# A fused recurrent layer on one core: token normalisation on ScalarE, and another order of the work on every engine

### Which function is being tuned?

```python
xn = (x - mean(x)) / sqrt(var(x) + 1e-5)
# mixer on rmsnorm(xn)
z, xBC, dt_raw = split(rmsnorm(xn, norm1_w) @ in_proj_w.T)
xBC = silu(causal_conv4(xBC, conv_w) + conv_b)
u, B, C = split(xBC)                 # 256 + 16 + 16
B, C = B / (norm(B) + eps), C / (norm(C) + eps)
dt = softplus(dt_raw + dt_bias)
# per token, head (4) and state (16): a damped rotation of (w, ys)
S = 1 / (1 + dt**2 * A)
w = S * (w - dt * A * ys + dt * B * u);  ys = ys + dt * w;  o = ys . C
h = xn + ((o + D * u) * silu(z)) @ out_proj_w.T
hn = rmsnorm(h, norm2_w)
s = h + (silu(hn @ gate_w.T) * (hn @ up_w.T)) @ down_w.T
# quantised branch on xn
q = round(xn / xs) as int8, xs = max|xn| / 127 per token
g = silu((q @ weight_q.T) * xs * weight_scale + bias)
out = x + s * g
```

### What was edited?

- The tokens of pair k+2 are normalised by ScalarE (scale and bias of one activation per tile) and no longer by VectorE, which computes the eight biases with one small operation.
- z: its first half is projected into W2 ahead of the transposes of the normalised h, its second half into X and Y between the two halves of these transposes. Before, both came late in the stage. The second half of u is now projected among the gate tiles (W0) and up tiles (W2), and its convolution is split around a feed.
- The rounding of the angles stands ahead of the skip and gate of the second sequence, and the sines ahead of the squares of h; the load of ScalarE's table for silu stands between the two groups of squares.
- The eps of the second norm is a 129th column in the squares; the guard of the squared norms of B and C is the bias of the logarithm that reads them.
- The first stage has an order of its own, which normalises pair 1 early and brings it through its projections and its step sizes.
- In the last stage GpSimd computes g * h + x while the feed-forward runs, and VectorE then adds g times the down projection; the quantised branch comes earlier there.
- Nine matmuls on a tile of ones, and two more in the last stage, go to no reader.

```diff
@@ GpSimd
-                TT(hst[:, 1, js], hst[:, 0, js], eps[:, 2, js], ALU.add).then_inc(h_eps, 1)
-                pool.wait_ge(h_eps, 2 * k + b + 1)
-                TT(hst[:, 1, js], hst[:, 1, js], mhalf[:, js], ALU.pow).then_inc(h_rstd, 1)
+                TT(hst[:, 1, js], hst[:, 0, js], mhalf[:, js], ALU.pow).then_inc(h_rstd, 1)
...
+                        if not has_next(k):
+                            TT(res[:, cc], g[:, cc], h[:, cc], ALU.mult).then_inc(sg_done, 1)
+                            pool.wait_ge(sg_done, 2 * k + b + 1)
+                            TT(res[:, cc], res[:, cc], xf[:, cc], ALU.add).then_inc(part_ready, 1)
+                            continue
@@ TensorE
+            def keep_busy(W, n):
+                for _ in range(n):
+                    mm(W, ones[:, 0:P], ones[:], start=True, stop=True)
+
+            pe.wait_ge(ones_set, 1)
+            keep_busy(W0[:, 0:SEQ], 9)
...
+                decays_to_compact(n, W2)
+                project(W1, win[:, DI:DI + P], nxt, u_mm)
+                pe.wait_ge(yg_ready, 4 * k + 4)
+                output_projection(k, par, 1)
+                pe.wait_ge(q_c, n + 1)
+                project(W2, win[:, 0:P], nxt, z_mm)
+                pe.wait_ge(h_ready, 2 * k + 2)
+                normalised_to_features(k, W0[:, 0:SEQ], 0)
+                pe.wait_ge(state, 2 * k + 2)
+                z_last(n, nxt, 0, X[:])
+                z_last(n, nxt, 1, Y[:])
+                normalised_to_features(k, W0[:, SEQ:T], 1)
+                gate_up(k, W0, 0, 0)
+                pe.wait_ge(sz_ready, 3 * n + 1)
+                gate_up(k, W2, 1, 0)
+                pe.wait_ge(sz_ready, 3 * n + 3)
+                quantised_branch(k, par, 0)
+                pe.wait_ge(gsilu, 3 * k + 1)
+                gate_up(k, W0, 0, 1)
+                pe.wait_ge(u_conv, 6 * n + 3)
+                project(W1, win[:, DI + P:2 * DI], nxt, u_mm)
+                pe.wait_ge(ff_ready, 3 * k + 1)
+                gate_up(k, W2, 1, 1)
+                pe.wait_ge(gsilu, 3 * k + 2)
+                gate_up(k, W0, 0, 2)
+                quantised_branch(k, par, 1)
+                pe.wait_ge(ff_ready, 3 * k + 2)
+                gate_up(k, W2, 1, 2)
+                pe.wait_ge(ke_ready, n + 1)
+                pe.wait_ge(g_scaled, NT * (k + 1))
+                keys_to_tokens(n, 0)
+                if has_norm(k):
+                    pe.wait_ge(gsilu, 3 * k + 3)
+                    front_tokens(k + 2, W0)
+                pe.wait_ge(u_ready, 2 * n + 2)
+                u_to_tokens(0, n, nxt, W1)
+                pe.wait_ge(ff_ready, 3 * k + 3)
+                u_to_tokens(1, n, nxt, W2)
+                if has_norm(k):
+                    pe.wait_ge(keT_ready, 2 * n + 1)
+                    front_bc(k + 2, par)
+                    front_dt(k + 2, par)
+                parts_in_place(n)
+                pe.wait_ge(uT_ready, 2 * n + 2)
+                pe.wait_ge(gsilu, 3 * k + 3)
+                down(k, 0)
+                scores(n, 0, 0)
+                down(k, 1)
@@ ScalarE
+            def normalise(m, par):
+                act.wait_ge(xn_ready, NT * m)
+                act.wait_ge(shift, m)
+                for j in range(NT):
+                    A(xn[:, par, j, :], xa[:, j, :], ACT.Identity, bias=st[:, 6, j:j + 1],
+                      scale=st[:, 1, j:j + 1]).then_inc(xn_ready, 1)
...
+                    half_angles(n)
+                    sines(n, True)
                     chunk_decays(n)
+                squares(k, 0)
...
+                act.preload_act_table_set("silu_and_others")
+                squares(k, 1)
+                last_tap(n, 0, nxt)
+                evacuate_hnT(k, W0[:, 0:SEQ], 0)
+                silu_z(n, W2)
+                evacuate_hnT(k, W0[:, SEQ:T], 1)
+                gate(0)
+                silu_z_last(n, 0, X[:])
+                silu_z_last(n, 1, Y[:])
                 if has_norm(k):
+                    normalise(k + 2, par)
+                gate(1)
+                last_tap(n, 1, nxt)
+                scale_quantised(k, par, 0)
+                silu_u(n, nxt, 0)
+                gate(2)
+                scale_quantised(k, par, 1)
+                place_own_queries(n)
+                evacuate_keys(n, 0)
+                silu_u(n, nxt, 1)
+                if has_norm(k):
+                    front_tokens(k + 2, par, W0)
+                evacuate_u(n, 0, W1)
+                evacuate_u(n, 1, W2)
+                if has_norm(k):
+                    front_tap(k + 2)
                     silu_g()
+                    silu_bc(k + 2)
+                    softplus(k + 2)
@@ VectorE
+            def shift_of_tokens(m):
+                dve.wait_ge(rstd, m + 1)
+                reused(dve, xn_ready, NT * m)
+                V.scalar_tensor_tensor(st[:, 6, :], mv[:, :, 0], -1.0, st[:, 1, :], ALU.mult, ALU.mult).then_inc(shift, 1)
...
+                normalise_bc()
+                key_steps()
+                angles()
+                angle_fractions()
+                add_skip(k, par, 1)
+                gate_outputs(k, par, 1)
+                add_mixer(k, par, 0)
+                key_base(W2)
+                query_base(W2)
+                add_mixer(k, par, 1)
+                rms_normalise_h(k, 0)
                 if has_norm(k):
+                    shift_of_tokens(k + 2)
+                keys()
+                rms_normalise_h(k, 1)
+                queries()
+                convolve(n, nxt, 0, W1)
+                feed(0)
+                if has_norm(k):
+                    rms_normalise(k + 2, par)
+                convolve(n, nxt, 1, W1, range(1))
+                feed(1)
+                convolve(n, nxt, 1, W1, range(1, TAPS - 1))
+                feed(2)
```

More of the change, by code:

```diff
@@ L101, in build @@
         mhalf = sb("mhalf", [P, NT])
-        eps = sb("eps", [P, 3, NT])
+        eps = sb("eps", [P, 2, NT])
         turn = sb("turn", [P, 1])
@@ L286, in _ @@
             nc.gpsimd.memset(eps[:, 1, :], 1e-6).then_inc(pool_set, 1)
[L287 removed]
+            nc.gpsimd.memset(hx[:, :, P:], float(np.sqrt(P * 1e-6))).then_inc(pool_set, 1)
+            nc.gpsimd.memset(floor[:], 1e-19).then_inc(pool_set, 1)
             nc.gpsimd.memset(tiny[:], 1e-6).then_inc(pool_set, 1)
@@ L340, in stage @@
                     nc.gpsimd.tensor_scalar(rx[:, :, MID:OWN], rx[:, :, MID:OWN], 0.0, None, ALU.min).then_inc(block_diff, 1)
-                    if has_norm(k):
+                    if has_cur(k) and has_norm(k):
                         norm_factors(k + 2)
@@ L434, in front, with front_dt @@
                 i_.then_inc(bc_mm, 1)
[L435 to L438, removed]
+            def front_dt(m, par):
                 for b in range(BP):
@@ L597, in decays_to_compact, with sum_squares, quantised_to_features @@
                 spread_bc(W, selc, 1)
+            def sum_squares(n):
+                pe.wait_ge(bc_sq, n + 1)
+                mm(Y[:, 0:BCW], row[:, R_ONES, :], bcs[:], start=True, stop=True).then_inc(ss_mm, 1)
+            def quantised_to_features(n):
+                pe.wait_ge(xq_ready, n + 1)
+                pe.wait_ge(ss_ln, 4 * n + 1)
+                for j in range(NT):
+                    i_ = transpose(Yb[:, P * j:P * j + P], xq[:, j, :], identb[:])
+                i_.then_inc(xqT_mm, 1)
@@ new lines, in parts_in_place, with first_stage @@
+            def parts_in_place(n):
+                pe.wait_ge(kc_in, LANES_IN * (n + 1))
+                pe.wait_ge(qd_ready, n + 1)
+                pe.wait_ge(qc_ready, 3 * (n + 1))
+            def first_stage():
+                front_tokens(0, W2)
+                front_bc(0, 0)
+                front_dt(0, 0)
+                project(W1, win[:, DI:DI + P], 0, u_mm)
+                project(W2, win[:, DI + P:2 * DI], 0, u_mm)
+                sum_squares(0)
+                quantised_to_features(0)
+                pe.wait_ge(later_in, LATER)
+                pe.wait_ge(scaled_later, 2)
+                decays_to_compact(0, W0)
+                pe.wait_ge(q_c, 1)
+                project(W0, win[:, 0:P], 0, z_mm)
+                pe.wait_ge(sz_ready, 1)
+                front_tokens(1, W0)
+                pe.wait_ge(xqT_ready, 1)
+                front_bc(1, 1)
+                pe.wait_ge(dt_ready, 1)
+                front_dt(1, 1)
+                for b in range(BP):
+                    z_last(0, 0, b, W0[:, SEQ * b:SEQ * b + SEQ])
+                pe.wait_ge(u_ready, 2)
+                u_to_tokens(0, 0, 0, W1)
+                u_to_tokens(1, 0, 0, W2)
+                pe.wait_ge(bc_conv, 6)
+                pe.wait_ge(ke_ready, 1)
+                keys_to_tokens(0, 0)
+                pe.wait_ge(uT_ready, 1)
+                parts_in_place(0)
+                scores(0, 0, 0)
@@ L599, in stage @@
             def stage(k, par):
                 n, nxt = k + 1, 1 - par
[L601 to L605, removed]
+                has_n = has_next(k)
+                if not has_cur(k):
```

(148 more changed lines are left out.)

358 lines of the change are left out of this document (102 added, 256 removed).

### What does the profiler show before the change?

One profiled execution on the slowest core, in us unless ns is written; L12 is line 12 of the kernel. 1 busy time (PEld: TensorE's weight loads), 2 busy tenths in 40 slices (PEclk: granted clock), 3 DMA queues, 4 the chain that ended last, 5 costly groups with the idle time before them and its releaser, 6 DMA issues.

```text
span 496.1 us, 11978 instructions
## 1 busy us (share of the span) xinstructions
PE 414.3 (83%) x4960; PEld 268.5 (54%) x4960; DVE 392.9 (79%) x659; ACT 304.7 (61%) x557; POOL 254.0 (51%) x236
## 2 busy tenths in 40 slices
PE   0724689699979999799979999799979997989794
PEld 0312367347744586357744676348644774458634
DVE  6789878887889889886989799878988688716422
ACT  2584564777665765777575865677467776560160
POOL 5064243454846367654845486744945452634126
PEclk9955869799997999799988999799979999799798
DMA  4103200310311130310230130311230031203001
GB/s 162 43 8 85 87 3 9 87 43 1 96 44 42 44 89 9 85 44 24 75 79 7 44 88 10 85 44 42 57 85 0 3 93 37 51 1 89 1 1 42
DMA packets 34118, 24.01 MB, mean 48 GB/s; under 512 B 4624, under 2 KB 29584, under 8 KB 34064
## 3 DMA queue, kind: packets, MB, share of 16 engines
q1 hardware_dynamic: 34064, 23.25, 17.9%
HBM read 9.87 MB, written 4.19 MB: 28 GB/s over the span
## 4 chain that ended last, share of the span: by engine, by line
PE 57%; ACT 20%; DVE 14%; issue 4%; POOL 2%; DMA 2%; POOLq 0%; DVEq 0%
PE W L532 20%; PE W L555 9%; PE W L465 6%; PE W L394 5%; PE W L493 4%; ACT u L779 3%; PE W L447 2%; DVE u L1009 2%; ACT L842 2%; ACT L866 2%; DVE xn L944 2%; PE W L423 2%; ACT hn L738 2%; DMA xa<-in_x 2%; ACT ekq L756 2%
## 5 line engine op out<-in xcount | busy, mean ns | idle before, releaser
L532 PE MATMUL W<-hnT,wgu 128*128 128x512 f32 (+1 forms) x192 | 103.2, 694 | 4.6 <-ACT hnT L742 4.5
L394 PE MATMUL W<-xrT,win 128*128 128x512 f32 x128 | 65.4, 626 | 11.8 <-DVE u L980 10.3
L532 PEld LDWEIGHTS W<-hnT,wgu 128*128 128x128 f32 (+1 forms) x192 | 39.6, 215 | 59.0 <-issue 40.4
L980 DVE SCALAR_TENSOR_TENSOR u<-W,col,u 128x1018 f32<-128x1018 f32 (+2 forms) x48 | 60.8, 1278 | 1.5
L877 ACT ACTIVATE sg<-W 128x1024 f32<-128x1024 f32 (+1 forms) x24 | 24.5, 1022 | 43.5 <-PE W L532 43.1
L991 DVE TENSOR_TENSOR gs<-W,row 128x1024 f32<-128x1024 f32 x32 | 39.0, 1218 | 13.5 <-PE W L465 13.5
L555 PEld LDWEIGHTS W<-wd,ff 128*128 128x128 f32 (+1 forms) x384 | 44.0, 191 | 8.7 <-issue 7.0
L555 PE MATMUL W<-wd,ff 128*128 128x128 f32 (+1 forms) x384 | 46.8, 278 | 1.4 <-ACT sz L808 1.3
L382 POOL TENSOR_TENSOR g<-g,h 128x512 f32<-128x512 f32 x16 | 20.4, 1275 | 46.7 <-DVE h L1033 46.7
L372 POOL TENSOR_TENSOR g<-g,row 128x1024 f32<-128x1024 f32 x8 | 18.9, 2362 | 47.6 <-ACT g L750 47.6
L1085 DVE TENSOR_TENSOR ff<-sg,W 128x1024 f32<-128x1024 f32 (+1 forms) x23 | 28.0, 1218 | 18.0 <-ACT sg L877 14.3
(11 more groups left out here) (146 smaller groups left out, 973.1 us busy)
## 6 DMA issues: line engine op xcount, KB each, us to landing
xa<-in_x SPq DMA_DIRECT2D x8, 512.0 KB, 3.8
kc<-kk SPq DMA_DIRECT2D x32, 128.0 KB, 2.4
qf<-qq SPq DMA_DIRECT2D x32, 128.0 KB, 2.4
xf<-in_x SPq DMA_DIRECT2D x8, 512.0 KB, 4.3
out<-res SPq DMA_DIRECT2D x16, 256.0 KB, 2.4
rt<-rx SPq DMA_DIRECT2D x32, 24.0 KB, 1.8
row<-in_rows SPq DMA_DIRECT2D x1, 384.0 KB, 3.8
wgu<-in_w_gu SPq DMA_DIRECT2D x1, 352.0 KB, 3.4
```

Source lines behind the costliest of these rows:

```text
L394: return mm(W[:, SEQ * b:SEQ * b + SEQ], w, xrT[:, par, b, TAPS - 1:], start=True, stop=True)
L532: return mm(W[0:w, SEQ * b:SEQ * b + SEQ], wgu[:, which, P * f:P * f + w], hnT[:, SEQ * b:SEQ * b + SEQ], start=True, stop=True)
L980: V.scalar_tensor_tensor(uv, W[:].rearrange("p (b t) -> p b t", b=BP)[:, :, 0:SEQ - sh], c(C_CW + TAPS * c_ + i), uv, ALU.mult, ALU.add).t ...
```

### What were the times without the change?

| | |
|---|---|
| time, median of 3 runs | 497.76 us (496.1 to 497.78) |
| profiled execution, its own time | 497.94 us |
| profiled execution, span | 496.1 us |
| TensorE matmul busy | 414.3 us (83%) |
| VectorE busy | 392.9 us (79%) |
| ScalarE busy | 304.7 us (61%) |
| GpSimd busy | 254.0 us (51%) |
| chain that ended last, by engine | PE 57%, ACT 20%, DVE 14%, issue 4%, POOL 2%, DMA 2% |

### Faster or slower?

The edit saved 6.4% of the run time.

The kernel after takes 464.41 us (median of 4 runs, 462.95 to 465.43) against 496.93 us of the kernel before in the same comparison. The ratio is 0.9362, with a 95% interval of 0.9293 to 0.9431. The profiled executions span 496.1 us before and 461.2 us after; the one after is the fastest of its four runs (462.95 us).

A forecast was written before the change was run, and what follows sets the result against it. TensorE was taken to pace the steady stages, busy 49.90 of 54.61 us, leaving 4.7 us of idle to gain from. Sum: 497.8 - 14 (steady stages) - 9 (prologue) - 3 (end) = 471.8 us; predicted 472 us, range 459 to 487.

The forecast's parts named there:

- 14 us from TensorE's gap in seven steady stages: Steady stages: TensorE's 2.92 us wait between transposing the halves of normalised h mostly closes, 2 us a stage over seven.
- 9 us from the prologue: Prologue: eight token operations, 8.68 us on VectorE's chain, run on ScalarE beside VectorE's keys and queries; 9 us gained.
- 3 us from the end: End: the halves no longer queue as multiply and add on GpSimd, 1.24 us each; 3 us with the rest.
- nothing takes work off TensorE, so the change can gain only from the 4.7 us of idle: Steady stages: TensorE is busy 49.90 of 54.61 us, so only its idle time in each of seven stages can shrink.
- the gap should mostly close: I take 2 us a stage: Steady stages: earlier squares and two z products close most of TensorE's 2.92 us gap; 14 us over seven stages.
- half of a row of 1.99 us: TensorE's gap in steady stages: the two z products put there were taken as half of what that row held.
- sooner sines and the dropped addition: Chain ending TensorE's gap: squares start about 1 us earlier, and 0.61 us drops out without the eps addition.
- VectorE loses eight token operations; I count nothing for that: Steady stages: VectorE, only partly on the chain, loses eight token operations a stage; no gain counted.
- The forecast part: Prologue: moving eight operations of 8.68 us from VectorE to ScalarE starts the next load and statistics sooner; 9 us.
- The forecast mechanism: End: the halves stop queueing as GpSimd multiply and add, 1.24 us each; VectorE does the little left; 3 us.
- The rival: Steady stages: ScalarE late at each hand-over, 4 us of new stalls a stage, about 514 us; slower by over 0.5% 0.10.
- ScalarE's token tile was taken as 0.3 us: Prologue: a like tile on ScalarE takes about 0.3 us, so the eight operations run beside VectorE's keys and queries.

### Why was the prediction right, and where its sizes were off?

The prediction was 472 us, by 14 us from TensorE's gap in seven steady stages, 9 us from the prologue and 3 us from the end; 464.41 us were measured, 32.5 us less than before. Direction and places were right; the steady stages (21.6 us in the traces) and the prologue (12.5 us) were taken too small, the end (0.6 us) too large, and these misses partly cancel.

**The main cause** is the order on TensorE in the steady stages. The kernel before left TensorE idle for 2.92 us between the two halves of the transposed h, and behind this gap its clock was 0.50 for 3.9 us. The change puts two z products, which it has to compute in any case, into the gap; 0.36 us of it is left and the clock stays at 1.00. With these two products moved behind the transposes, and all else of the change kept, the kernel took 488.2 us: three quarters of the gain were gone, 3.3 us of each stage. By an estimate, half of that came with the clock: in the one stage in which it stayed at 1.00 all the same, TensorE was still 1.6 us late.

**The step that was mis-sized** is "nothing takes work off TensorE, so the change can gain only from the 4.7 us of idle", and from it "the gap should mostly close: I take 2 us a stage". It counted the idle time alone. A stage in fact fell from 54.61 to 51.28 us: TensorE's idle time by 1.03 us (the gap by 2.56, while new waits for ScalarE and VectorE came), and its busy time by 2.30 us, with the same work. The durations of the gate tiles in the trace of before held this already: their 16 rows took 9.37 us, and in the stages of after eight such rows take 3.69 us. The filling of the gap was misread as well: the two z products were taken as half of a row of 1.99 us, but such a row is two products, and in the gap they take 1.9 us. What was hoped from sooner sines and the dropped addition, 1.6 us, came to 0.8: the second half is transposed 2.71 us behind the start of the first instead of 3.51 us. Neither of the two was tried alone.

The clock is not the whole of it. With two empty matmuls in the gap of the kernel before, the kernel took 490.0 us, only 7 us less. The clock stayed at 1.00 behind three of its seven gaps, and the stages behind these were 1.0 us shorter than before; some 2.0 us of TensorE's time were won in each, and about half went into waits. Useful work in the gap counts twice: it keeps the clock, and it is no longer in front of anything.

**"VectorE loses eight token operations; I count nothing for that"** was right for the kernel before: with the tokens on ScalarE alone it took 496.6 us, a ratio of 1.0016. It was wrong as a picture of the change. In the new order the feeds of VectorE lie close to TensorE's need of them. Put back on VectorE behind the first feed (its product of a gate tile and an up tile), where GpSimd multiplies the queries, the eight operations took 7.12 us, TensorE idled 4.59 us for a feed, its clock fell to 0.50, and the kernel took 497.3 us: the gain was gone. Put back at an earlier place, behind VectorE's last operation for the queries, they took 2.1 us in the three stages where GpSimd was silent (51.20 to 52.28 us each) and 3.8 us in the three where it was not (53.42 to 54.48 us), and the kernel took 475.6 us. The two parts of the change thus need each other, and their prices when undone, 24 and 33 us, do not add up to the gain.

**The prologue**, 9 us predicted, gave 12.5 us up to the first transposes of the loop. The forecast part, the eight operations of 8.68 us off VectorE's chain, shows as 6.5 us at the first masked scores. The other 6.0 us came in the first stage, at a clock of 1.00 instead of 0.81, and part of that is chance: in four other executions, of kernels that are nearly the same up to there, the clock was 0.76 to 0.92, and the first transposes came 1.3 to 4.5 us later. So the prologue's gain was 8.0 to 12.5 us, with the 9 us inside. What the nine warm-up matmuls are worth was not tried by itself.

**The end**, 3 us predicted, gave 0.6 us from the last masked scores on. The forecast mechanism was there: from the down projection on, 11.74 us became 9.72 us. It was given back by a collision that the prediction had not seen: the quantised branch, now earlier, let GpSimd multiply g just when VectorE normalised h, which took 2.87 us instead of 0.69. With that multiply of g moved 3 us later, the last stretch fell from 39.70 to 36.07 us.

**The rival**, ScalarE late at each hand-over with 4 us of new stalls a stage, did not come about: TensorE's longest waits for ScalarE in a stage of after are 0.8 and 0.4 us, and VectorE's for ScalarE's token tiles is 1.6 us. ScalarE's token tile was taken as 0.3 us; eight took 3.07 us, so 0.4 us each, which still fitted.

### What carries over to other kernels?

A gap in TensorE can cost its own length and then the rows behind it at the lower clock; look at the granted clock behind a gap before pricing it, and fill it with work that stands later on the same engine rather than with empty matmuls. Here taking 2 us of useful work out of the gap cost the new kernel 24 us, and two empty matmuls in the gap brought the old one 7 us; the two numbers come from different kernels, and the same filler was not tried in both. Before an operation is moved between VectorE and GpSimd, or in time, lay the two timelines side by side: a short VectorE operation may last as long as the GpSimd operation beside it. A part that brings nothing alone can be what another part stands on, so undo parts one by one in the new kernel as well as adding them to the old one.

### What did the runs show of the hardware?

The length of a gap between two small groups of matmuls did not alone decide whether the granted clock fell. Behind 2.92 us, in the kernel before, it was 0.50 in all seven stages. Behind 2.10 to 2.18 us, with the z products moved out of the gap, it fell to 0.50 in six and stayed at 1.00 in one. Behind the 1.20 us that two empty matmuls left, it fell in four and stayed in three. Behind 0.29 to 0.37 us, in the kernel after, it stayed in all seven. What else decides is open.

VectorE's busy time can hide waiting: the kernel after has eight operations fewer on VectorE in a stage and the same 47.8 us. The eight token operations took 3.4 us before. Two others now take 2.9 us more: the multiply for xr, 1.23 us before and a median of 2.28 us after, falls beside GpSimd's multiplies of the queries, and the small operation for the scales, 128 x 8, 0.41 us before and 2.25 us after, beside its multiply of g:

```profile
251.07 2.37 POOL L379 TENSOR_TENSOR g<-g,row 128x1024 f32<-128x1024 f32 x1
...
251.21 2.25 DVE L1057 TENSOR_SCALAR xscl<-st 128x8 f32<-128x8 f32 x1
```
